# Between two attention layers: three small products and one subtraction are issued at other slots of the loop of maxima

## The diff under test

The g products of the chunks 2 and 3 are issued with the slots 8 to 15 instead of 0 to 7, those of the chunks 4 to 7 with the slots 16 to 31 instead of 12 to 27. `project(7)` follows slot 13 instead of slot 11. TensorE's two waits ahead of banks 0 and 1 move with their g products, by four slots each. VectorE makes the low part of chunk 6 after the reduction of slot 5 instead of 3. No instruction is added or taken away.

```diff
-        LOW_AFTER_SLOT = (3, 15)
+        LOW_AFTER_SLOT = (5, 15)
...
-            G_AT = {0: 2, 1: 3, 3: 4, 4: 5, 5: 6, 6: 7}
+            G_AT = {2: 2, 3: 3, 4: 4, 5: 5, 6: 6, 7: 7}
             TAPS_AT = {1: (5,), 3: (6,), 5: (7,), 7: (8,)}
             for n in range(SLOTS):
                 c, i = divmod(n, 4)
                 if n == 0:
                     pe.wait_ge(low_ready, 4)
-                if n == 12:
+                if n == 16:
                     pe.wait_ge(x1_ready, CHUNKS)
-                if n == 20:
+                if n == 24:
                     pe.wait_ge(gt_ready, 2)
                 max_slot(n)
                 if c in G_AT:
                     project_g(nc, pe, both, G_AT[c], i)
...
                 if n == 9:
                     both.add_pool_sum()
-                if n == 11:
+                if n == 13:
                     project(nc, pe, both, 7)
```

## The computation

```python
def _L1_conv_ref(x, Wg, bg, Wt, bt, Wp, bp, Ww, bw):
    g_x = _proj(x, Wg, bg).transpose(0, 2, 1)         # 4096 x 32
    theta_x = _proj(x, Wt, bt).transpose(0, 2, 1)     # 4096 x 32
    phi_x = _proj(x, Wp, bp)                          # 32 x 4096
    f = jnp.einsum('bnd,bdm->bnm', theta_x, phi_x)
    f_div_C = jax.nn.softmax(f, axis=-1)
    y = jnp.einsum('bnm,bmd->bnd', f_div_C, g_x)
    ...
    return W_y + x
```

## The kernel as it stood

| what | value |
|---|---|
| median of 3 runs | 611.29 us (611.24 to 612.28) |
| profiled execution, its own time | 611.76 us |
| span of its slowest core, 3 | 610.0 us |
| spans of the eight cores | 597.2 to 610.0 us |
| mean granted TensorE clock, cores 0, 1, 6, 7 | 0.984 to 0.989 |
| mean granted TensorE clock, cores 2, 3, 4, 5 | 0.941 to 0.943 |
| busy share of the span: PE, DVE, POOL, ACT | 96%, 82%, 70%, 56% |
| chain that ended last: PE, DVE, issue, ACT, POOL | 82%, 11%, 3%, 2%, 1% |

### One profiled run, no edit

One profiled execution on the slowest core, in us unless ns is written; L12 is line 12 of the kernel. 1 busy time (PEld: TensorE's weight loads), 2 busy tenths in 40 slices (PEclk: granted clock), 3 DMA queues, 4 the chain that ended last, 5 costly groups with the idle time before them and its releaser, 6 DMA issues.

```text
span 610.0 us, 10256 instructions; the slowest of 8 cores (597.2 to 610.0 us)
## 1 busy us (share of the span) xinstructions
PE 588.1 (96%) x3916; PEld 338.5 (56%) x3916; DVE 498.5 (82%) x768; ACT 341.4 (56%) x631; POOL 424.0 (70%) x249
## 2 busy tenths in 40 slices
PE   8989999979899999999999999999999999999995
PEld 3335545467656656565565656656566565566441
DVE  2378688798969988889798898988889888888993
ACT  2130231403211667767677777777677766767771
POOL 3026676698940348898898988989889898898400
PEclk9988888888887899999999999999999999999998
DMA  8511000000438577979779797797977979879600
GB/s 191 119 41 41 3 2 1 2 3 1 100 82 182 104 142 152 199 141 204 153 152 207 151 206 152 153 203 153 202 158 153 207 146 191 168 152 206 123 17 18
DMA packets 15233, 75.93 MB, mean 124 GB/s; under 512 B 2512, under 2 KB 2512, under 8 KB 7568
## 3 DMA queue, kind: packets, MB, share of 16 engines
q0 software_dynamic: 8352, 60.82, 49.9%
q1 hardware_dynamic: 6544, 14.18, 10.0%
q10 hardware_dynamic: 288, 0.27, 0.2%
HBM read 5.93 MB, written 2.10 MB: 13 GB/s over the span
## 4 chain that ended last, share of the span: by engine, by line
PE 82%; DVE 11%; issue 3%; ACT 2%; POOL 1%; DVEq 0%; POOLq 0%; ACTq 0%
PE ps L1156 20%; PE ps L1047 19%; PE ps L1071 18%; PE ps L602 7%; DVE tmax L1238 3%; PE ps L619 3%; PE ps L650 3%; PE ps L1098 2%; PE ps L651 2%; DVE av L413 2%; PE ps L681 2%; PE ps L584 1%; PE ps L1056 1%; DVE quads_late L1315 1%; PE ps L658 1%
## 5 line engine op out<-in xcount | busy, mean ns | idle before, releaser
L1238 DVE TENSOR_REDUCE tmax<-ps 128x1 f32<-128x512 f32 x512 | 317.7, 681 | 52.1 <-PE ps L1047 51.4
L1218 ACT ACTIVATE prob<-ps 128x512 f32<-128x512 f32 x512 | 266.4, 606 | 90.2 <-PE ps L1156 83.3
L1156 PE MATMUL ps<-th,ph 100*128 100x512 f32 x512 | 213.4, 423 | 1.0 <-ACT prob L1218 0.7
L1047 PE MATMUL ps<-ph,th 96*128 96x512 f32 x512 | 211.9, 416 | 0.3
L1156 PEld LDWEIGHTS ps<-th,ph 100*128 100x128 f32 x512 | 97.0, 191 | 79.2 <-issue 37.7
L1071 PE MATMUL ps<-prob,gt 128*32 128x512 f32 x1024 | 123.3, 598 | 0.1
L1047 PEld LDWEIGHTS ps<-ph,th 96*128 96x128 f32 x512 | 99.4, 194 | 23.1 <-DVE tmax L1238 6.2
L953 POOL TENSOR_TENSOR quads_late<-prob 128x2048 f32<-128x2048 f32 x22 | 101.1, 4595 | 13.6 <-ACT prob L1218 13.6
L554 POOL TENSOR_TENSOR acc<-acc,av 128x512 f32<-128x512 f32 x49 | 63.3, 1293 | 22.5 <-DVE av L413 18.3
L413 DVE TENSOR_TENSOR av<-ps,vp 128x512 f32<-128x512 f32 x72 | 47.6, 683 | 20.1 <-PE ps L651 20.0
L1071 PEld LDWEIGHTS ps<-prob,gt 128*32 128x32 f32 x1024 | 26.9, 109 | 60.9 <-issue 37.7
(11 more groups left out here) (109 smaller groups left out, 538.4 us busy)
## 6 DMA issues: line engine op xcount, KB each, us to landing
quads_late<-prob POOLq DMA_DIRECT2D x43, 1024.0 KB, 9.2
quads_early<-prob POOLq DMA_DIRECT2D x15, 1024.0 KB, 9.4
xw<-in_x SPq DMA_DIRECT2D x16, 297.0 KB, 5.3
out_dram<-osb SPq DMA_DIRECT2D x16, 128.0 KB, 9.2
th<-kp SPq DMA_DIRECT2D x16, 64.0 KB, 2.0
ph<-kp SPq DMA_DIRECT2D x16, 64.0 KB, 2.0
th<-kp SPq DMA_DIRECT2D x2, 512.0 KB, 8.5
ph<-kp SPq DMA_DIRECT2D x2, 512.0 KB, 9.3
```

The costliest lines, as they stand in the source:

```text
L1047: nc.tensor.matmul(ps[:, ring_bank("slot", n), :], th[j][0:KR, q0:q0 + P], ph[j][0:KR, (k // 4) * CH:(k // 4 + 1) * CH], start=True, stop= ...
L1156: nc.tensor.matmul(ps[:, score_bank(n), :], ph[j][0:KR + ROWS, t * P:(t + 1) * P], th[j][0:KR + ROWS, cols], start=True, stop=True).then_i ...
L1218: nc.scalar.activation(prob[:, prob_slot(g, t), :], ps[:, score_bank(MT * g + t), :], ACT.Exp).then_inc(exp_done, 1)
L1238: nc.vector.tensor_reduce(tmax[:, m % 2, k % 4, k // 4:k // 4 + 1], ps[:, ring_bank("slot", n), :], AX_X, ALU.max).then_inc(max_free, 1)
```

## On the chip

Run time went down by 2.3%.

Timed beside the kernel before, six runs of the changed kernel took 597.00 to 609.90 us, median 608.95 us; the kernel before took 611.24 to 612.28 us, median 611.98 us. The comparison puts the two runs at 597 us against the 612 us of before: ratio 0.9765, 95% interval 0.9741 to 0.9788. Those two runs differ from the other four in one thing that lies outside the changed code: no core of theirs had TensorE's clock at 0.81 through layer 0. Of the kernel before, the profiled execution had it on four cores, and all six runs took the time, over 611 us, that this kernel takes with it. When both kernels were timed again, runs without it could be set against each other: 601.11 us before (median of 11) and 597.25 us after (mean of two), ratio 0.9936 (0.9919 to 0.9954).

What follows compares the result with a forecast made beforehand. TensorE bounds the stretch between the layers until 178.4 us, then a serial handover of 3.2 us, then VectorE; 1.9 us gained at the maxima, less 0.1 us for the clock, gives 609.5 us, range 607.5 to 611.4 us.

Steps and rivals of the forecast that it cites:

- The time of the g products: TensorE before the last chunk's sum: 1.6 us leave slots 0 to 7, 0.4 us return, sum done 1.2 us earlier.
- The handover, from the scale to the last projection: Between the layers: VectorE restarts 0.67 us earlier with two reductions fewer, 1.24 us; 1.9 us gained at the maxima.
- the way from the end of the projection to the next reduction: End of the handover: last projection ends near 180.4 us, slot 14 can be reduced from about 180.95 us.
- The clock at the first scores: Clock at 0.50 at 198 to 200 us: up to 1 us of the gain may be lost, 0.1 us taken.
- The alternative: Slots 28 to 31: g products keep TensorE busy enough that the clock does not fall, another 1 to 1.5 us.
- a longer low clock and 612.5 us: First scores: clock falls earlier or stays at 0.50 longer, costing over 1.9 us; slower by over 0.2% had chance 0.09.
- Low part of chunk 6: VectorE's low part two slots later: costs nothing, as its columns are first used at slot 24.

## Afterwards

### Why the prediction was wrong, and where it was right

The forecast was 609.5 us, 1.8 us less than before, in a range of 607.5 to 611.4 us. Measured were a median of 608.95 us in all runs, and 597.2 us in the two that the comparison takes, 2.35% less. That the median of all six lies near the forecast is in part luck: it is a median over runs of two kinds, and with the clock of 0.81 in both kernels the change is worth about 3 us, not 1.8 us.

**Main cause of the measured outcome.** Of the 14.3 us between the slowest cores of the two profiles, 610.0 and 595.7 us, 10.7 us are TensorE's granted clock in layer 0 (the kernel before's own cores at full clock end by 599.3 us), and 3.6 us are the change. The kernel before takes 612.3 us (median) where some core has a clock of 0.81 from about 45 to 200 us, and 601.1 us where none has (one run of 44 on one chip, eleven of eleven on another). The changed kernel takes 608.8 to 610.0 us and 597.0 to 597.5 us. Like against like, that is 601.11 to 597.25 us, ratio 0.9936 (0.9919 to 0.9954), and with the 0.81 in both kernels 612.3 to 608.9 us (medians of all such runs). The rest of the ratio of 0.9765 comes from runs of unlike clock.

**What the change itself does.** Its 3.6 us are three gains: the last chunk's sum is done 1.4 us earlier, as TensorE no longer has g products of the chunks 2 and 3 ahead of it; VectorE has two slots more to reduce while the last projection is made, 1.2 us; and the clock of 0.50 around the first scores is shorter or gone, about 1 us.

**The step that failed for the range.** The prediction took 611.3 us as the kernel's one time and subtracted from it. Its own profile held the other one: four cores at a mean clock of 0.985 with spans of 597 to 599 us beside four at 0.942 with 608 to 610 us, all with the same work. The slowest core sets the time, so one execution in which no core has the low clock is worth 11 us, more than any term of the sum. A range that left this out could not hold the result.

**The time of the g products: right mechanism, size too small.** Forecast was that the last chunk's sum is done 1.2 us earlier, at 0.20 us for each slot's g product (two matmuls in the trace), six slots net. Measured were 1.61 us at the clock of 0.81 (13.30 to 11.69 us from the last low part of layer 0 to the scale) and 1.43 us at full clock (11.64 to 10.21 us). With the g products of the chunks 2 and 3 alone put back at slots 0 to 7, the stretch was 11.64 us again. What was mis-sized is the g product: a round of two slots and one term of the sum took 2.11 us with g products and 1.58 us without, 0.27 us a slot and not 0.20 us, because what stands behind a g product also took 0.07 us more. Six times 0.27 us is 1.6 us.

**The handover, from the scale to the last projection: right, and also too small.** Forecast was that VectorE restarts with slot 14 3.75 us after the scale begins (177.2 to 180.95 us), with two reductions fewer left, together 1.9 us by the negated maxima, so 0.7 us from the handover itself. Measured were 2.6 us at both clocks: 1.61 + 1.00 us at 0.81, 1.43 + 1.20 us at full clock. The term that was too long is the way from the end of the projection to the next reduction: the forecast had 0.55 us (180.4 to 180.95 us), the kernel before 0.29 us (181.33 to 181.62 us) and the changed one at 0.81 took 0.30 us, so that VectorE restarted 3.43 us after the scale (176.33 to 179.76 us). At full clock VectorE reduces six slots behind the scale without a gap and is the limit itself; at 0.81 it still waits 0.35 us. With the last projection alone back behind slot 11, its idle 1.35 us and the old 16.05 us from scale to maxima were back. With the g products of the chunks 2 and 3 early instead, that stretch was 14.85 us at 0.81, not 15.05 us: standing ahead of the last projection, they give 0.2 us of their 1.61 us back, so that at either clock they are worth 1.42 us by the negated maxima and the two slots 1.2 us.

**The clock at the first scores: named, but in the sum with the wrong sign.** The prediction counted 0.1 us of the gain as lost to it, and gave as an alternative that g products at slots 28 to 31 keep TensorE busy and bring 1 to 1.5 us. The alternative is what came, in part: the low clock of 0.50 (1.2 GHz) lasted 7 to 14 us on every core before and 0 to 7 us after, and from the negated maxima to the end the cores that never had the 0.81 took 415.6 us before (median of 6 cores, 415.5 to 415.9) and 414.6 us after (median of 14 cores, 414.2 to 416.3; the means are 415.6 and 414.8 us). Moving the g products of chunk 7 away from slots 28 to 31 brought the low clock back on all eight cores, with 415.1 and 415.8 us on the two undisturbed ones ("undisturbed" are the cores that never had the 0.81); seven extra matmuls behind slots 28 to 34, whose result nothing uses, removed it from all eight, with 413.9 to 414.6 us. The Trainium skill, in "TensorE: Matmul & The Clock Gate", Part 1, says that the default state is throttled and that activity releases the throttle. The trace agrees: TensorE's activity in that place was changed, and the 0.50 went. The other way round, a longer low clock and 612.5 us, did not come: the two cores at 0.81 that were profiled took 414.8 and 415.6 us from the negated maxima on, such cores of before 415.4 to 416.2 us.

**Does it add up?** In the means, 1.43 + 1.20 + 0.8 us are 3.4 us, and undisturbed cores went from 598.2 to 594.8 us, 3.4 us. The slowest one, which sets the time, went from about 599.3 to 595.5 us, 3.8 us, where no core had the 0.81: its last stretch gained more, as the two cores that end layer 0 last took 415.5 and 415.9 us for it before, and the four such cores 414.3 to 414.6 us after.

**Low part of chunk 6.** That it costs nothing was right; the 0.98 us that it had waited for ScalarE is gone, but the stretch up to the scale didn't depend on it: with the low part late and only the g products of the chunks 2 and 3 early, it stayed at 11.64 us.

**What stays open.** Why some cores get the 0.81 and when. On one chip the kernel before had it in 43 of 44 executions and three variants of the changed one in all 28; on another the kernel before in none of 11, the changed one in 4 of 6, the one with extra matmuls in none of 4. The first timing and this last one point opposite ways: in the first the changed kernel was without it in two of six and the kernel before, by its times, in none; in the last the changed kernel alone had it. So how often the change brings the 0.81 on or keeps it off is not known, and a run with it costs 11 to 12 us, three times the gain. Open too is what made four cores slower still, at a mean clock of 0.82 to 0.83, in two runs of the kernel before (661.83 and 665.95 us) and in one of the changed kernel with the last projection behind slot 11 (663.04 us).

### What to carry to other kernels

Look at the clock and span of every core before a time is taken as the kernel's: equal work at two clocks means that the kernel has more than one time, and a change is judged by cores of the same clock. Take work off the engine that leads to a serial handover, put it behind that handover, and put just enough independent work in front of it that the next engine doesn't run dry. In a stretch where TensorE waited for VectorE, the small matmuls were free here, and kept the clock up for the stretch that TensorE limits next; count the cost of a small matmul from the chain, with what it adds to its neighbour.

### What the runs showed of the hardware

The granted clock of 0.81 came to cores in pairs (0 and 1, 2 and 3, 4 and 5, 6 and 7), often with the other pair of the die at full clock in the same execution. In the profiled executions it began 42 to 45 us into the span and ended at 201 to 206 us, although TensorE is busy without a gap behind that. It cost a core about 12 us (medians 597.9 and 609.8 us before, 595.0 and 607.1 us after). The Trainium skill, in "TensorE: Matmul & The Clock Gate", Part 1, has a peak-current limiter that takes the whole die to 13/16 of the clock once three of its cores run dense matmuls and holds it while the load lasts. The level agrees (0.81); the reach and the duration don't: here, in the kernel before, cores 2 and 3 were at 0.81 while 0 and 1 of their die stood at 1.00, and in layer 1 all eight stood at 1.00 with TensorE busy for 20.00 of the 20 us from 225 to 245 us. The measurement decides for this kernel.

A g product in fp32, two matmuls of 64 columns in the trace and 0.20 us by their own row in the chain, cost 0.27 us at a clock of 0.81, since what stands behind it took 0.07 us more (a slot of maxima 0.33 instead of 0.26 us, a term of the sum 1.12 instead of 1.05 us).

The clock of 0.50 around the first scores left all eight cores with seven matmuls of 96x512 more in a stretch where TensorE waited for VectorE; without them it was there for 3.4 to 6.8 us on all eight.
